# A state-space mixer and a sliding-window attention in one launch: units of the mixer in another order, attention's masked probabilities split over two engines

## The diff under test

In the mixer: (a) the skip multiply of a unit's last tile moves from GpSimd to VectorE (`skip_last`), and at chunk 0 VectorE copies the new state out of PSUM before it adds the diagonal term to y, where it did so after; the wait for the skip multiplies stands behind the copy. (b) GpSimd waits for VectorE's tree of sums of squares of the chunk before ahead of one `low_part` in each of chunks 1 to 3. (c) The splitting of the first four output weight tiles of a group moves from steps 6, 7, 8, 9 to 4, 6, 8, 9.

In attention: (d) VectorE makes the masked high part straight from PSUM, then the low part; the masked low part is made by GpSimd (`cut_low`); PE starts on the products with the high parts before the low ones are there. (e) In the last five steps VectorE makes the low parts of the probabilities ahead of the reciprocal of the next step's row sums, and the first roots of the following norm move into GpSimd's loop.

```diff
--- before.py
+++ after.py
@@ -94,6 +94,7 @@
     return pe.matmul(out, ll, rh, start=False, stop=stop)
 
 
+OUT_STEPS = (4, 6, 8, 9)
 OUT_FIRST = 4
 
 
@@ -781,8 +782,8 @@
                     act.wait_ge(hs_turned, hs_s * q + 1)
                     act.activation(Btok[:, :, :], duo[1][:, :].rearrange("p (c n) -> p c n", n=P),
                                    ACT.Copy).then_inc(b_moved, 1)
-                if q and q % B == 0 and 6 <= n < CT:
-                    out_high(q // B, n - 6)
+                if q and q % B == 0 and n in OUT_STEPS:
+                    out_high(q // B, OUT_STEPS.index(n))
                 if q == Q - 1:
                     for t in {7: (0, 1)}.get(n, ()):
                         n1.norm(act, t)
@@ -919,7 +920,6 @@
             pool.wait_ge(small_in[q % 2], 64 * (q // 2) + 64)
             decayed(q, 0)
             skip_of(q, GT - 2)
-            skip_of(q, GT - 1)
             for c in range(BT_):
                 if 0 < c < last_chunk:
                     pool.wait_ge(off_mm, OFFS * q + c)
@@ -927,6 +927,7 @@
                     pool.tensor_tensor(per(state[:, :]), per(state[:, :]), factor(q, EAL, c),
                                        ALU.mult).then_inc(st_dec, 1)
                 if c:
+                    pool.wait_ge(tree, 3 * (BT_ * q + c))
                     low_part(gate_item(q + 1, 2 * c + 2))
                 low_part(gate_item(q + 1, 2 * c + 3))
                 if c:
@@ -1017,6 +1018,13 @@
             dve.wait_ge(wo_high, GT * g + t + 1 - OUT_FIRST)
             dve.scalar_tensor_tensor(out=wol[:, t, :], in0=wraw[:, t % 2, :], scalar=normw[:, t:t + 1],
                                      in1=plain(woh[:, t, :]), op0=ALU.mult, op1=ALU.subtract).then_inc(wo_low, 1)
+
+        def skip_last(q):
+
+            dve.wait_ge(skip_in[q // B % 2], 32 * (q // B // 2) + 32)
+            dve.wait_ge(hs_turned, hs_s * q + CT - 1)
+            dve.tensor_scalar(uT[:, GT - 1, :], uT[:, GT - 1, :], skip[:, q // B % 2, 2 * GT - 2:2 * GT - 1], None,
+                              ALU.mult)
 
         def rest(q, c):
 
@@ -1159,8 +1167,8 @@
                         n1_moments(3)
                         n1.variance(dve, 1)
                         n1.sum_offset(dve, 0)
-                if q and q % B == 0 and n >= 6:
-                    out_low(q // B, n - 6)
+                if q and q % B == 0 and n in OUT_STEPS:
+                    out_low(q // B, OUT_STEPS.index(n))
             mask(q, 0)
             mixed(q, 0)
             values(q, GT - 2)
@@ -1193,24 +1201,26 @@
                     dve.wait_ge(off_scaled, OFFS * q + c)
                     dve.tensor_tensor(uT[:, :, cs], uT[:, :, cs], ea[:, :, :], ALU.add).then_inc(base_s, 1)
                     dve.wait_ge(base_s, OFFS * q + c)
+                if c == 0:
+                    skip_last(q)
+                    dve.wait_ge(st_mm, OFFS * q + 1)
+                    if q:
+                        dve.wait_ge(off_mm, OFFS * q)
+                    for i in range(2):
+                        last = dve.tensor_copy(half(state, i), state_bank[i][:, :])
+                    last.then_inc(st_new, 1)
+                    dve.wait_ge(skipped, (GT - 1) * (q + 1))
+                    dve.wait_ge(st_new, OFFS * q + 1)
                 dve.wait_ge(diag_mm, n + 1)
-                if c == 0:
-                    dve.wait_ge(skipped, GT * (q + 1))
                 for i in range(2):
                     last = dve.tensor_tensor(uT[:, 4 * i:4 * i + 4, cs], tiles(duo[i][:, :]),
                                              uT[:, 4 * i:4 * i + 4, cs], ALU.add)
                 last.then_inc(y_s, 1)
-                if c < last_chunk:
+                if 0 < c < last_chunk:
                     dve.wait_ge(st_mm, OFFS * q + c + 1)
-                    if c:
-                        dve.wait_ge(st_dec, (OFFS - 1) * q + c)
+                    dve.wait_ge(st_dec, (OFFS - 1) * q + c)
                     for i in range(2):
-                        if c:
-                            last = dve.tensor_tensor(half(state, i), half(state, i), state_bank[i][:, :], ALU.add)
-                        else:
-                            if q:
-                                dve.wait_ge(off_mm, OFFS * q)
-                            last = dve.tensor_copy(half(state, i), state_bank[i][:, :])
+                        last = dve.tensor_tensor(half(state, i), half(state, i), state_bank[i][:, :], ALU.add)
                     last.then_inc(st_new, 1)
                 dve.wait_ge(y_s, n + 1)
                 dve.wait_ge(gate_silu, GT * (q + 1))
...
@@ -1802,6 +1812,11 @@
                 pool.wait_ge(rope_parts, 3 * (r + 1))
                 pool.tensor_tensor(qk[:, h, b * S:(b + 1) * S], ra[:, r % 2, :], rb[:, r % 2, :], ALU.add).then_inc(roped, 1)
 
+            def cut_low(s):
+
+                pool.wait_ge(p_low, s + 1)
+                pool.tensor_tensor(pl[:, 1, :, :], plain(pl[:, 0, :, :]), allowed, ALU.mult).then_inc(p_cut_low, 1)
+
             def split_steps(u):
                 if u >= HALVES:
                     return
@@ -1826,6 +1841,8 @@
                 j, t = s // NT, s % NT
                 u, items = ahead_items(s)
                 rope_add(u, items[0])
+                if s >= 0 and two_tiles(s) and t != 2:
+                    cut_low(s)
                 for h in items[1:]:
                     rope_add(u, h)
                 if t % BT_ == BT_ - 1:
@@ -1838,15 +1855,16 @@
                                 pool.tensor_tensor(wol[:, e, :], wo[:, e, :], plain(woh[:, e, :]),
                                                    ALU.subtract).then_inc(wo_low, 1)
                         own_low(j + 1, h)
+                if t == 2:
+                    cut_low(s)
+                if TAIL <= s < TAIL + 4:
+                    (n3.sum_root if s % 2 else n3.root)(pool, (s - TAIL) // 2)
+
             def last_add(g):
                 for t in n4.tiles(g):
                     pool.wait_ge(rows_s, LAST_ROWS[t])
                     pool.tensor_tensor(x[:, t, :], x[:, t, :], acc[:, t, :], ALU.add).then_inc(n4.added_s, 1)
 
-            n3.root(pool, 0)
-            n3.sum_root(pool, 0)
-            n3.root(pool, 1)
-            n3.sum_root(pool, 1)
             n3.root(pool, 2)
             n4.root(pool, 0)
             n3.sum_root(pool, 2)
@@ -2004,18 +2022,28 @@
             def weigh(s):
 
                 t = s % NT
-                pe.wait_ge(p_low, s + 1)
                 pe.wait_ge(v_low, s // BT_ + 1)
                 if s:
                     pe.wait_ge(o_low, s)
-                v = t - 1 if two_tiles(s) else t
-                last = product(pe, pvb, (vh[:, v, :], vl[:, v, :]), (flat(ph[:, 0, :, :]), flat(pl[:, 0, :, :])),
-                               True, not two_tiles(s))
                 if two_tiles(s):
+                    b, i = t // BT_, t % BT_ - 1
+                    own, cut = [flat(ph[:, e, :, :]) for e in range(2)]
+                    own_low, cut_low = [flat(pl[:, e, :, :]) for e in range(2)]
                     pe.wait_ge(step_low, s // BT_ + 1)
-                    b, i = t // BT_, t % BT_ - 1
-                    last = product(pe, pvb, (vsh[:, b, i, :], vsl[:, b, i, :]),
-                                   (flat(ph[:, 1, :, :]), flat(pl[:, 1, :, :])), False, True)
+                    pe.wait_ge(p_moved, s + 1)
+                    pe.matmul(pvb, vh[:, t - 1, :], own, start=True, stop=False)
+                    pe.matmul(pvb, vl[:, t - 1, :], own, start=False, stop=False)
+                    pe.wait_ge(p_cut, two_tile_steps(s))
+                    pe.matmul(pvb, vsh[:, b, i, :], cut, start=False, stop=False)
+                    pe.matmul(pvb, vsl[:, b, i, :], cut, start=False, stop=False)
+                    pe.wait_ge(p_low, s + 1)
+                    pe.matmul(pvb, vh[:, t - 1, :], own_low, start=False, stop=False)
+                    pe.wait_ge(p_cut_low, two_tile_steps(s))
+                    last = pe.matmul(pvb, vsh[:, b, i, :], cut_low, start=False, stop=True)
+                else:
+                    pe.wait_ge(p_low, s + 1)
+                    last = product(pe, pvb, (vh[:, t, :], vl[:, t, :]), (flat(ph[:, 0, :, :]), flat(pl[:, 0, :, :])),
+                                   True, True)
                 last.then_inc(pv_mm, 1)
 
             def output(s):
@@ -2108,14 +2136,10 @@
 
                 dve.wait_ge(p_moved, s + 1)
                 if two_tiles(s):
-                    dve.tensor_tensor(pl[:, 0, :, :], turn_bank[s % 2].rearrange("p (h q) -> p h q", q=P), plain(ph[:, 0, :, :]),
-                                      ALU.subtract).then_inc(p_cut, 1)
-                    dve.tensor_tensor(ph[:, 1, :, :], plain(ph[:, 0, :, :]), allowed, ALU.mult)
-                    dve.wait_ge(p_cut, two_tile_steps(s))
-                    dve.tensor_tensor(pl[:, 1, :, :], plain(pl[:, 0, :, :]), allowed, ALU.mult).then_inc(p_low, 1)
-                else:
```

(14 more changed lines are left out.)

## The computation

```python
proj = einsum('bsd,ed->bse', x, in_proj_w)          # gate 8192, hs 8192, B and C 2048, dt 128
hBC = silu(causal_conv4(hs|B|C) + conv_b)
dt = clip(softplus(dt + dt_bias), 0, 100)
...                                                  # per head and chunk of 128 tokens:
Y_diag = einsum('bzlhn,bzshn,bhzls,bzshp->bzlhp', C, B, L, hs * dt)
states = einsum('bzlhn,bhzl,bzlhp->bzhpn', B, decay_states, hs * dt)
Y_off = einsum('bzlhn,bzhpn,bhzl->bzlhp', C, prev_states, exp(A_cum))
y = Y_diag + Y_off + hs * D
g = y * silu(gate)                                   # then an RMS norm per group of 1024 channels
return einsum('bsi,oi->bso', rms(g) * norm_w, out_proj_w)
```

```python
allowed = (j <= i) & (j > i - 128)
attn = softmax(where(allowed, q @ k.T * sm_scale, neg))
out = (attn @ v) @ wo
```

## The kernel as it stood

| | |
|---|---|
| time, median of 3 runs | 2674.93 us (2672.75 to 2680.65) |
| the profiled execution's own time, its span | 2677.65 us, 2675.9 us |
| PE matmul busy, 2536.7 us | 95% |
| VectorE (DVE) busy, 2012.0 us | 75% |
| ScalarE (ACT) busy, 1704.0 us | 64% |
| GpSimd (POOL) busy, 1213.8 us | 45% |
| granted TensorE clock, mean | 0.989 |
| PE busy in a stretch of the mixer (400 to 500 us) | 98.87 of 100 us |
| PE busy in a stretch of attention (2300 to 2500 us) | 199.91 of 200 us |
| PE busy in the last stretch (2600 to 2676 us) | 48.97 of 76 us |

### Profiler output for the unedited kernel

One profiled execution on the slowest core, in us unless ns is written; L12 is line 12 of the kernel. 1 busy time (PEld: TensorE's weight loads), 2 busy tenths in 40 slices (PEclk: granted clock), 3 DMA queues, 4 the chain that ended last, 5 costly groups with the idle time before them and its releaser, 6 DMA issues.

```text
span 2675.9 us, 37640 instructions
## 1 busy us (share of the span) xinstructions
PE 2536.7 (95%) x13167; PEld 2028.1 (76%) x13167; DVE 2012.0 (75%) x2888; ACT 1704.0 (64%) x3515; POOL 1213.8 (45%) x843
## 2 busy tenths in 40 slices
PE   6999999999999999999999997899989999999996
PEld 5787777777787777777777776688778888888874
DVE  4777877877877878778778779754477787778777
ACT  5767667667667667667667666899344555545553
POOL 2645645645646646536536644100443344334422
PEclk9999999999999999999999998999999999999998
DMA  5434334334334334333333432443101110001000
GB/s 172 122 97 137 115 100 138 100 112 133 99 120 128 104 116 123 113 113 114 125 109 117 126 116 99 122 118 95 50 24 40 40 40 33 18 30 40 16 1 32
DMA packets 168905, 244.04 MB, mean 91 GB/s; under 512 B 47632, under 2 KB 115344, under 8 KB 158352
## 3 DMA queue, kind: packets, MB, share of 16 engines
q1 hardware_dynamic: 168720, 241.65, 28.7%
HBM read 236.36 MB, written 5.24 MB: 90 GB/s over the span
## 4 chain that ended last, share of the span: by engine, by line
PE 74%; DVE 14%; POOL 5%; issue 4%; ACT 2%; DMA 0%; SPq 0%; DVEq 0%; POOLq 0%; ACTq 0%
PE mb L92 12%; PE mb L94 11%; PE mb L93 11%; PE bank L92 7%; PE bank L94 7%; PE bank L93 7%; PE pair L1991 3%; PE mb L589 3%; PE mb L601 3%; PE mb L611 2%; DVE tmp L954 2%; POOL uT L874 2%; DVE hs L982 2%; PE mb L469 1%; DVE sgT L994 1%
## 5 line engine op out<-in xcount | busy, mean ns | idle before, releaser
L852 POOL TENSOR_TENSOR in_wl<-ring,in_wh 128x512 fp32r<-128x512 f32 x288 | 419.6, 1458 | 585.5 <-ACT in_wh L643 585.1
L92 PE MATMUL mb<-xh,in_wh 128*128 128x512 f32 x1152 | 478.8, 416 | 3.3 <-POOL in_wl L852 1.6
L954 DVE SCALAR_TENSOR_TENSOR tmp<-mb,cw,tmp 128x511 f32<-128x511 f32 (+2 forms) x480 | 357.3, 747 | 138.1 <-ACT tmp L767 126.1
L94 PE MATMUL mb<-xh,in_wl 128*128 128x512 f32 x1152 | 456.1, 396 | 0.0
L93 PE MATMUL mb<-xl,in_wh 128*128 128x512 f32 x1152 | 455.7, 396 | 0.0
L653 ACT ACTIVATE mix<-mix,msmall 128x128 f32<-128x128 f32 x1024 | 306.2, 389 | 44.5 <-DMA mix<-row_decays 44.3
L767 ACT ACTIVATE tmp<-mb,cw 128x512 f32<-128x512 f32 x160 | 124.6, 779 | 273.8 <-PE mb L94 273.8
L1803 POOL TENSOR_TENSOR qk<-ra,rb 128x512 f32<-128x512 f32 x80 | 103.0, 1287 | 377.2 <-DVE rb L2092 377.2
L92 PEld LDWEIGHTS mb<-xh,in_wh 128*128 128x128 f32 x1152 | 217.7, 189 | 57.2 <-issue 14.5
L94 PEld LDWEIGHTS mb<-xh,in_wl 128*128 128x128 f32 x1152 | 216.9, 188 | 51.9
L93 PEld LDWEIGHTS mb<-xl,in_wh 128*128 128x128 f32 x1152 | 217.6, 189 | 46.8 <-issue 4.1
(11 more groups left out here) (287 smaller groups left out, 6087.7 us busy)
## 6 DMA issues: line engine op xcount, KB each, us to landing
ring<-in_w_in SPq DMA_DIRECT2D x288, 256.0 KB, 4.0
mix<-row_decays SPq DMA_DIRECT2D x64, 1024.0 KB, 5.6
tmp<-exp_rows SPq DMA_DIRECT2D x96, 256.0 KB, 3.9
wraw<-in_w_out SPq DMA_DIRECT2D x64, 256.0 KB, 4.7
wqkv<-in_w_qkv SPq DMA_DIRECT2D x8, 1536.0 KB, 6.5
q<-in_codes SPq DMA_DIRECT2D x14, 768.0 KB, 6.4
am<-in_scales SPq DMA_DIRECT2D x28, 384.0 KB, 5.1
wo<-in_w_o SPq DMA_DIRECT2D x8, 1024.0 KB, 4.8
```

The lines of the kernel that those rows point to most:

```text
L92: pe.matmul(out, lh, rh, start=start, stop=False)
L94: return pe.matmul(out, ll, rh, start=False, stop=stop)
L852: pool.tensor_tensor(wl[:, it % 2, :], ring[:, it % RING, :], plain(wh[:, it % 2, :]), ALU.subtract).then_inc(w_low, 1)
L954: ins = dve.scalar_tensor_tensor(out=tmp[:, n % TMP, a:], in0=step_bank[n % 4][:, 0:512 - a], scalar=cw[:, n, TAPS - 1 - a:TAPS - a], in1= ...
```

## Measured

The edit saved 0.53% of the run time.

The changed kernel takes 2659.39 us, median of 7 runs (2653.64 to 2667.25), against 2674.93 us (2670.59 to 2680.65). The ratio is 0.9947, 95% interval 0.9936 to 0.9957: 14 us, or half of the 28 us forecast, and inside the range. The profiled executions are further apart than the medians (spans 2675.9 and 2654.6 us), so the parts read from those two traces add up to 21 us. PE's busy time is 2536.9 us where it was 2536.7, so in these two traces it is the waits that moved.

The account below looks back on a forecast made before the run. PE was taken to bound the kernel, so only its waits could be returned. The terms 18 + 3 + 3 + 4 + 3 - 3 = 28 us gave 2647 us, with a range of 2631 to 2664 us.

Parts of the forecast that it names:

- the largest term: Mixer, chunk 1 of each unit: PE's wait for the copied state, 18.7 us in 15 pieces, returned nearly whole, 18 us.
- The copy comes earlier: Mixer: GpSimd's last skip tile ends 1.8 us earlier, copies run in VectorE's gap, y ends about 1.5 us earlier.
- the mean wait: Mixer, chunk 1: PE's wait for the copied state per piece, 18.7/15 = 1.25 us, to be covered nearly whole.
- The order of tree and split: Mixer: ordering the tree and GpSimd's low part shortens PE's 10.4 us wait for the squares by 3 us, perhaps nothing.
- The weight splits in another place: Mixer: the splits' new place shortens PE's 10.6 us wait for the convolved tiles by 3 us, perhaps nothing.
- a stretched first matmul: Attention: the first matmul, 475 ns against 399 ns, 64 times, is 5 us; 4 us counted as returned.
- the end of the loop: Attention: part of the 9.7 us of idle time before the first matmul, at the loop's end, returns; 3 us.
- new waits: Attention: GpSimd's masked low part, queued behind six weight splits at every eighth step, costs 3 us.
- The strongest counter-case: GpSimd delivers weights and masked parts late, PE stands 1 us more in 48 chunks and 48 steps: 2753 us at worst; slower 0.04.

## Looking back

### Why the prediction was right in direction and twice too large in size

The main cause of the measured outcome: the change gives 14 us (ratio 0.9947) and not 28, because its largest part, the state copied ahead of the adds with the last skip tile on VectorE, brings nothing. With that part alone the kernel took 2676.05 us against 2676.27 us. It takes away PE's wait for the copied state (18.7 us) and puts 19.9 us in front of PE's next product, in the even units, where VectorE and GpSimd now get in each other's way; and behind these longer waits the clock falls, so that the matmuls of its profiled execution, the slowest of ten, took 17.6 us longer. What does bring the gain is GpSimd's wait for the tree of squares (6 us alone; the mixer's three parts together 7 us) and attention's parts (8 us alone); 6 + 8 = 14, each of the two good to 2 or 3 us. That the time lay inside the stated range was in part luck: the largest term was not there, and two small ones came out at twice their size.

Point by point:

- PE bounds the kernel and only waits can be returned. Right for this pair: PE's busy time is 2536.7 us before and 2536.9 after. But a change can also take through the clock: with the state copy and the last skip tile moved alone, PE was without work 10 us less and the kernel was no faster, as the same matmuls took 2554.3 us in that trace.
- The copy comes earlier by moving it ahead of the adds and the last skip tile off GpSimd, and PE's product with the state starts about 1.5 us earlier. Right in size, with 1.3 us: it starts 7.1 us behind the unit's first diagonal product (516.94 and 509.8 us) where it started 8.4 us behind it (722.93 and 714.5). The way was another than forecast: y was to end 1.5 us earlier. GpSimd's last skip tile does end 1.5 us earlier, but the adds now stand behind the copies, and y ends at 7.0 us where it ended at 7.2 us, in most odd units even 0.3 us later. What PE no longer waits for is the 1.28 us of the copies.
- This returns the mean wait nearly whole, 18 us. This is the step that failed. I stopped at the first product behind the copy and didn't follow VectorE and GpSimd to the next one. In odd units 0.9 to 1.3 us stayed gained. In even units VectorE's multiply that makes the next chunk's mix (L970, now L971) collided with GpSimd. The gate multiply, too, now begins 1.25 us earlier, at 7.05 us, and GpSimd's multiply of 1.9 us had begun at 6.7 or 6.9 us: this held the gate multiply and the mix behind it. The earlier PE product releases GpSimd's decay of the state (L927) earlier; it then began ahead of VectorE's mix (519.05 and 519.40 us) where it used to begin behind it (725.07 and 724.41 us), and the mix went from 2.28 to 3.99 us. The gate multiply went from 1.69 to 2.65 us. The experiment that shows it: with GpSimd made to wait for the mix in even units, the mix takes 2.29 us again in all of them, PE's wait ahead of the diagonal product of chunk 1 falls from 12.5 to 3.4 us over units 2 to 14, and the kernel falls by a further 7 us, to 2654.02 us, 22 us below the kernel before.
- On top of the wait comes the clock. In unit 8 of the kernel with this part alone, the granted clock in chunk 1, right behind a wait of 3.1 us, was 0.85 (part of it at 1.2 instead of 2.4 GHz), and the chunk took 20.1 us instead of 17.2. No term of the sum held that.
- The order of tree and split was put at 3 us and "could be nothing". It is 6 us alone: three additions of the tree take 1.47 us without GpSimd beside them and took 3.62 us with it. The wait of 10.4 us for the squares went altogether (120 to 1640 us). The term was mis-sized because I took the tree's length for its own and didn't see the collision in it. It isn't all its own: with the state copy and the last skip tile moved alone, this wait fell to 2.3 us as well.
- The weight splits in another place, put at 3 us: the wait for convolved tiles fell from 10.6 to 7.8 us, 2.8 us. Near, by the traces, though the 3 us were set without working. It was not run alone, but this wait is 10.6 us in the two traces that have one of the other two mixer parts alone, and 7.8 us with all three. With these splits at steps 4, 6, 7, 8 that wait is 19.8 us and the kernel takes 2664.79 us, so the place matters both ways.
- Attention was put at 4 us: 4 for a stretched first matmul, 3 for the end of the loop, less 3 for new waits. It is 8 us (5 to 11) run alone, 5 to 6 us by the traces. The stretch was no wait: this matmul still takes 477 ns (475 before) though it no longer stands behind the making of the low parts. There is no new wait for the masked low part (0.0 us of idle time ahead of that product). The gain is in the first four steps of attention and in the last seven (1.9 us each), and in small steps of 0.3 us per key head between (1.8 us); at the start, one stretch of lower clock (3.4 us), behind PE's wait of 2.3 us for the output weights, fell away. Two terms, the 4 and the less 3, were nothing, and cancelled but for 1 us; the rest came from places that the sum didn't hold. That 4 us lay as near as it did was luck.
- The strongest counter-case, weights and masked parts delivered late by GpSimd, did not come: PE's wait for the low parts of the weights is 1.5 us, before 1.6. GpSimd did the harm in another way, by standing in VectorE's way.

The Trainium skill's page "SBUF — State Buffer", section "SBUF: two separate sides", names this rule: the port pair that VectorE and GpSimd share is an exclusive lock, so that of a VectorE instruction with two inputs in SBUF and a GpSimd one that reads SBUF "whichever ... starts first gets the pair for the whole instruction", and the other blocks. The traces agree: in unit 4 of the changed kernel the gate multiply ends 1.08 us after GpSimd's multiply does (518.40 and 519.48 us), nearly its own length of 1.22 us, and the mix ends 2.15 us after the decay of the state (521.24 and 523.39 us), nearly its own 2.28 us. In the five even units where GpSimd's multiply starts 0.2 to 0.6 us later, behind the gate multiply's start, it is GpSimd's that is stretched (2.9 us instead of 1.91) and the mix takes 3.04 to 3.12 us and not 3.99.

This fits the scatter too. Which of the two begins first hangs on some tenths of a us, and these on a load of output weights for which ScalarE waits just before chunk 0: in the changed kernel it waits 1.83 and 1.98 us in the two even units with the slow mix, and 2.19 to 2.43 us in the five without. The changed kernel's seven runs span 13.6 us (2653.64 to 2667.25); with GpSimd held they span 2.2 us (four runs), and with the splits at steps 4, 6, 7, 8, where no mix of chunk 1 was slow either, 3.8 us (eight runs). That this race is the whole cause isn't shown: the kernel before, with no slow mix in its trace, spans 10.9 us in 24 runs.

What stays open: whether attention's part is nearer to 5 or to 8 us, why each key head gives 0.3 us, and how much of the time of the state copy and the last skip tile is lost by the waits and how much by the clock in a usual execution.

### What to carry to other kernels

When a wait of the bounding engine is to be taken away, follow the engines that it releases up to the next product that they feed, and look at which pairs of VectorE and GpSimd instructions then begin in another order. An instruction of VectorE with two SBUF inputs that takes longer than its shortest instance of the same shape was here not a long instruction but a wait for GpSimd; it can be settled by a semaphore that lets the critical one go first, as the wait for the tree did here. Price a new wait of PE of 2 to 3 us higher than its length, for the clock that may fall behind it. One profiled execution shows one outcome of such a race, so a part's worth is taken from repeated runs of the part alone.

### What the runs showed of the hardware

- VectorE and GpSimd, both working in SBUF, took turns by whole instructions: the same mix (128x2048) took 2.28, 3.04 or 3.99 us depending on what of GpSimd ran as it began. VectorE instructions with one input in PSUM kept their length: the scaling of 128x512 took 674 to 694 ns in all 96 cases of the changed kernel, 59 of them beside an instruction of GpSimd.
- A few tenths of a us decided it: in the changed kernel, where GpSimd's multiply started 6.7 or 6.9 us behind the unit's first diagonal product, chunk 0 took 15.0 or 15.1 us; where it started 7.1 to 7.3 us behind it, 13.5 to 13.7 us. The gate multiply started at 7.05 us in all seven.
- A wait of PE of 2.5 to 3.1 us ahead of chunk 1 was followed by a lower granted clock there in 12 of 16 cases, over units 2 to 14 of all traces: 0.91 over chunk 1 of unit 2 of the changed kernel (18.9 us instead of 17.2), 0.85 over that of unit 8 with the state copy and the last skip tile moved alone (20.1 us). Waits of 1.3 to 1.6 us in the same place, seven cases, were not followed by one: chunk 1 then took 17.2 us.
